# Reordering the loads and the first stage of a two-layer graph network kernel

**Profile.** One profiled execution on the slowest core, in us unless ns is written; L12 is line 12 of the kernel. 1 busy time (PEld: TensorE's weight loads), 2 busy tenths in 40 slices (PEclk: granted clock), 3 DMA queues, 4 the chain that ended last, 5 costly groups with the idle time before them and its releaser, 6 DMA issues.

```text
span 2125.7 us, 57020 instructions
## 1 busy us (share of the span) xinstructions
PE 1905.8 (90%) x17407; PEld 1612.4 (76%) x17408; DVE 1677.3 (79%) x4502; ACT 1487.0 (70%) x5259; POOL 1510.9 (71%) x1593
## 2 busy tenths in 40 slices
PE   9999899899898898988889989889899899898896
PEld 7787777777787777777777777777777777777776
DVE  5788888888888888887658888888888888888875
ACT  3687777777777777776457777777777777777764
POOL 4677777777777777777247777777777777777761
PEclk6999999999999999999999999999999999999998
DMA  6233333333333333333123333333333333333321
GB/s 185 70 76 75 74 73 76 73 74 75 74 73 74 75 74 73 75 73 74 26 63 77 73 76 73 74 74 75 73 75 74 74 73 76 73 74 74 74 65 39
DMA packets 162759, 158.02 MB, mean 74 GB/s; under 512 B 85699, under 2 KB 136312, under 8 KB 162714
## 3 DMA queue, kind: packets, MB, share of 16 engines
q0 software_dynamic: 75264, 128.55, 25.2%
q1 hardware_dynamic: 83914, 26.36, 5.2%
q10 hardware_dynamic: 3536, 2.52, 0.4%
HBM read 151.19 MB, written 6.10 MB: 74 GB/s over the span
## 4 chain that ended last, share of the span: by engine, by line
DVE 22%; issue 21%; POOL 18%; PE 17%; DMA 16%; ACT 3%; DVEq 2%; POOLq 1%; ACTq 0%; SPq 0%
POOL e_src L364 18%; DMA e_src<-ftab,idx 16%; PE PS L883 9%; DVE msg L702 3%; DVE hot L604 3%; DVE t L675 3%; PE PS L875 3%; DVE p L699 2%; DVE msg L709 2%; DVE hT L659 2%; PE PS L866 2%; DVE msg L701 1%; DVE msg L706 1%; PE PS L933 1%; ACT e_sh L409 1%
## 5 line engine op out<-in xcount | busy, mean ns | idle before, releaser
L364 POOL DMA_INDIRECT e_src<-ftab,idx x1568 | 1483.1, 946 | 515.7 <-issue 471.9
L883 PEld LDWEIGHTS PS<-hot,msg 128*97 128x97 f32 x12544 | 1136.8, 169 | 300.4 <-issue 174.1
L883 PE MATMUL PS<-hot,msg 128*97 128x97 f32 x12544 | 1196.7, 254 | 157.2 <-ACT msg L416 82.1
L416 ACT ACTIVATE msg<-p,sh 128x64 f32<-128x64 f32 x3136 | 790.7, 335 | 407.2 <-DVE p L699 406.9
L409 ACT ACTIVATE e_sh<-e_src,sh 128x160 f32<-128x160 f32 x1568 | 539.7, 416 | 6.5 <-DMA e_src<-ftab,idx 1.0
L667 DVE TENSOR_TENSOR em<-e_src,PS 128x384 f32<-128x384 f32 x392 | 217.0, 554 | 280.3 <-DMA e_src<-ftab,idx 279.2
L875 PE MATMUL PS<-w_sb,hT 64*128 64x192 f32 x3136 | 368.2, 352 | 33.5 <-DVE hT L659 17.1
L875 PEld LDWEIGHTS PS<-w_sb,hT 64*128 64x128 f32 x3136 | 251.9, 188 | 78.6 <-DVE hT L659 32.5
L866 PE MATMUL PS<-es,w_sb 32*128 32x256 f32 x784 | 276.8, 433 | 1.2 <-DVE XY L566 0.7
L393 ACT ACTIVATE sig<-PS 128x256 f32<-128x256 f32 x392 | 144.8, 369 | 145.5 <-PE PS L866 145.4
L675 DVE TENSOR_REDUCE t<-em 128x128 f32<-128x384 f32 x392 | 229.7, 586 | 0.0
(11 more groups left out here) (108 smaller groups left out, 429.7 us busy)
## 6 DMA issues: line engine op xcount, KB each, us to landing
e_src<-ftab,idx POOLq DMA_INDIRECT x1568
es<-es_t SPq DMA_DIRECT2D x196, 64.0 KB
idx<-src_t SPq DMA_DIRECT2D x196, 4.0 KB
sh<-sh_t SPq DMA_DIRECT2D x196, 16.0 KB
ftab<-FT ACTq DMA_DIRECT2D x6, 320.0 KB, 5.0
XY<-x_nodes SPq DMA_DIRECT2D x6, 320.0 KB, 7.6
ftab<-FT SPq DMA_DIRECT2D x6, 320.0 KB, 2.5
nodes_out<-XY SPq DMA_DIRECT2D x6, 320.0 KB
```

What stands on the lines that cost most here:

```text
L364: pool.indirect_dma_start(out=e_src[:, q, u, :], out_offset=None, in_=ftab, in_offset=bass.IndirectOffsetOnAxis(ap=idx[:, half, k:k + 1], ...
L416: ins = act.activation(msg[:, k, u, 1 + m, 0:S0], p1[:, k, u, :], ACT.Copy, scale=sh[:, half, k * U + u, 1 + m:2 + m])
L883: ins = pe.matmul(s_ps(k)[:, c, 0:width], msg[:, k, u, c, :], onehot[:, u, :], start=(u == 0), stop=(u == U - 1))
```

**Timings so far.**

| | us |
|---|---|
| median of 3 runs | 2123.62 (2123.5 to 2124.89) |
| profiled execution, its own time | 2127.61 |
| its span in the trace | 2125.7 |
| PE busy | 1905.8 (90%) |
| DVE busy | 1677.3 (79%) |
| POOL busy (of it gathers, x1568) | 1510.9 (1483.1) |
| ACT busy | 1487.0 (70%) |
| mean granted TensorE clock | 0.971 |

**Computes.**

```python
sc = concat(x0 @ Wsc0, x1 @ Wsc1) * a          # self part, one row per node
f  = concat(x0 @ Wl1_0, x1 @ Wl1_1) * a        # feature table, one row per node
e  = f[edge_src]                               # gather, one row per edge
w  = silu(edge_scalars @ Wfc1) @ Wfc2          # weights of each edge
mid = products of w, e and edge_attr           # messages, 4 x 96 per edge
n  = segment_sum(mid, edge_dst) / count
x  = layernorm(x + sc + alpha(n) * (n @ Wl2) * a)
```

**Patch.** On SyncE's queue only group 0's x columns are loaded ahead of the destinations `rows_i`, and the node rows of x are loaded once ScalarE has evacuated all seven feature groups, instead of one after another from the fifth product on. On ScalarE's queue the node factors `a` are loaded first, and the columns `x_b` come in two pieces, the first with group 0's. VectorE clears its three small tiles and reduces the destinations before its first evacuation, and makes the row tables before its first update of `XY` instead of after the second. TensorE runs three zero products at the start instead of four, and one zero product of half the width (256 columns) before each group of self products.

```diff
--- before.py
+++ after.py
@@ -180,7 +180,7 @@
         s_xtab = sem("s_xtab")
         s_acc0 = sem("s_acc0")
         s_xa = [sem(f"s_xa{g}") for g in range(NG)]
-        s_xb = sem("s_xb")
+        s_xb = [sem(f"s_xb{k}") for k in range(2)]
         s_junk = sem("s_junk")
         s_f0 = sem("s_f0")
         s_f0a = sem("s_f0a")
@@ -253,10 +253,9 @@
                 sp.dma_start(x_a[:, c], x_ta[:, c]).then_inc(s_xa[g], 16)
 
             sp.dma_start(wts[0][:, 0:C_HEAD], wts0[:, 0:C_HEAD]).then_inc(s_whead, 16)
-            for g in range(3):
-                load_x_cols(g)
+            load_x_cols(0)
             sp.dma_start(rows_i[:, :, :], dst_rows).then_inc(s_rows, 16)
-            for g in range(3, NG):
+            for g in range(1, NG):
                 load_x_cols(g)
             sp.dma_start(wts[0][:, C_HEAD:C_END], wts0[:, C_HEAD:C_END]).then_inc(s_wts[0], 16)
 
@@ -303,7 +302,8 @@
             sp.dma_start(more_i[0:1, :], more[:, 1, :]).then_inc(s_tab, 16)
 
             for g in range(NG):
-                sp.wait_ge(s_f0, min(NG, 5 + g))
+                if g == 0:
+                    sp.wait_ge(s_f0a, NG)
                 t = tiles_of(g)
                 sp.dma_start(XY[:, t[0]:t[-1] + 1, :], x_v[:, t[0]:t[-1] + 1, :]).then_inc(s_xld[g], 16)
                 if g == BASE_AT:
@@ -481,11 +481,14 @@
                         self_scaled(j + 3)
                     normed(1, j)
 
-            act.dma_start(x_b[:, :, :, :].rearrange("p g c n -> p (g c n)"), x_tb).then_inc(s_xb, 16)
+            first = GT // 2 * NP
+            flat_b = x_b[:, :, :, :].rearrange("p g c n -> p (g c n)")
             act.dma_start(a_sb[:, :], attr).then_inc(s_attr, 16)
+            act.dma_start(flat_b[:, 0:first], x_tb[:, 0:first]).then_inc(s_xb[0], 16)
 
             act.wait_ge(s_const, 5)
             act.activation(sig[0:CH, 0, 0:1], zero_col[:, :], ACT.Sigmoid)
+            act.dma_start(flat_b[:, first:], x_tb[:, first:]).then_inc(s_xb[1], 16)
             act.wait_ge(s_attr, 16)
             for g in range(NG):
                 act.wait_ge(s_f0, g + 1)
@@ -537,28 +540,46 @@
             vec.memset(p1[:, 0, 0:2, :], 0.0).then_inc(s_junk, 1)
             vec.wait_ge(s_whead, 16)
             scale_products(0)
+            vec.memset(extra_at[:, :], 0)
+            vec.memset(body_row[:, :], 0)
+            vec.memset(zero_f[:, :], 0.0)
             vec.wait_ge(s_attr, 16)
             vec.tensor_scalar(a_ang[:, :], a_sb[:, :], 0.1 / math.sqrt(960), None, ALU.mult)
             vec.tensor_scalar(a_conv[:, :], a_sb[:, :], 1.0 / math.sqrt(960), None, ALU.mult)
             then(vec.tensor_tensor(a2[:, :], a_sb[:, :], a_sb[:, :], ALU.mult))
             then(vec.tensor_scalar(a2[:, :], a2[:, :], 1.0 / 96, None, ALU.mult))
-            vec.memset(extra_at[:, :], 0)
-            vec.memset(body_row[:, :], 0)
-            vec.memset(zero_f[:, :], 0.0)
+            vec.wait_ge(s_rows, 16)
+            vec.tensor_reduce(more[:, 0, :], rows_i[:, :, :], AX.X, ALU.min)
+            then(vec.tensor_reduce(lo_hi[:, 1, :], rows_i[:, :, :], AX.X, ALU.max))
+            then(vec.tensor_tensor(lo_hi[:, 0, :], lo_hi[:, 1, :], more[:, 0, :], ALU.subtract))
+
+            then(vec.tensor_scalar(lo_hi[:, 1, :], lo_hi[:, 0, :], WX - WIN, 0, ALU.add, ALU.max))
+            vec.tensor_scalar(more[:, 1, :], lo_hi[:, 1, :], WX_SHIFT, None, ALU.arith_shift_right).then_inc(s_lohi, 1)
             for g in range(NG):
                 if len(tiles_of(g)) > 1:
                     vec.wait_ge(s_f0, g + 1)
                     for k, i in list(enumerate(tiles_of(g)))[1::2]:
                         ins = vec.tensor_scalar(FT[:, i, :], product_ps(g % 3, k), a_sb[:, i:i + 1], None, ALU.mult)
                     ins.then_inc(s_f0v, 1)
-                if g == 1:
-                    vec.wait_ge(s_rows, 16)
-                    vec.tensor_reduce(more[:, 0, :], rows_i[:, :, :], AX.X, ALU.min)
-                    then(vec.tensor_reduce(lo_hi[:, 1, :], rows_i[:, :, :], AX.X, ALU.max))
-                    then(vec.tensor_tensor(lo_hi[:, 0, :], lo_hi[:, 1, :], more[:, 0, :], ALU.subtract))
-
-                    then(vec.tensor_scalar(lo_hi[:, 1, :], lo_hi[:, 0, :], WX - WIN, 0, ALU.add, ALU.max))
-                    vec.tensor_scalar(more[:, 1, :], lo_hi[:, 1, :], WX_SHIFT, None, ALU.arith_shift_right).then_inc(s_lohi, 1)
+            vec.wait_ge(s_const, 6)
+
+            vec.wait_ge(s_tab, 32)
+            vec.tensor_copy(base_f[:, :], base_i[:, :]).then_inc(s_basef, 1)
+            then(vec.tensor_copy(more_f[:, :], more_i[:, :]))
+            vec.tensor_tensor_scan(extra_at[0:1, 1:NS + 1], more_f[:, :], zero_f[:, :], 0.0, ALU.add,
+                                   ALU.add).then_inc(s_xtab, 1)
+            rows = body_row[0:1, :].rearrange("p (b c) -> p b c", c=8)
+            by_body = base_i[0:1, :].rearrange("p (b q) -> p b q", q=4)
+            extra_by_body = extra_at[0:1, 0:NS].rearrange("p (b q) -> p b q", q=4)
+            vec.tensor_copy(rows[:, 0:NB, 1:4], by_body[:, :, 0:3])
+            vec.tensor_copy(rows[:, 1:NB + 1, 0:1], by_body[:, :, 3:4])
+            vec.wait_ge(s_xtab, 1)
+            vec.tensor_copy(rows[:, 0:NB, 5:6], extra_by_body[:, :, 3:4])
+            vec.tensor_copy(rows[:, 0:NB, 6:7], extra_by_body[:, :, 0:1])
+            vec.tensor_copy(rows[:, 1:NB + 1, 4:5], extra_by_body[:, :, 3:4])
+            vec.tensor_copy(rows[:, 0:NB, 7:8], extra_at[0:1, 4:NS + 4].rearrange("p (b q) -> p b q", q=4)[:, :, 0:1])\
+                .then_inc(s_xtab, 1)
+
             for g in range(NG):
                 vec.wait_ge(s_y0, g + 1)
                 vec.wait_ge(s_xld[g], 16)
@@ -566,26 +587,6 @@
                     ins = vec.scalar_tensor_tensor(out=XY[:, i, :], in0=product_ps((NG + g) % 3, k), scalar=a_sb[:, i:i + 1],
                                                    in1=XY[:, i, :], op0=ALU.mult, op1=ALU.add)
                 ins.then_inc(s_xy0, 1)
-                if g == 1:
-                    vec.wait_ge(s_const, 6)
-
-                    vec.wait_ge(s_tab, 32)
-                    vec.tensor_copy(base_f[:, :], base_i[:, :]).then_inc(s_basef, 1)
-                    then(vec.tensor_copy(more_f[:, :], more_i[:, :]))
-                    vec.tensor_tensor_scan(extra_at[0:1, 1:NS + 1], more_f[:, :], zero_f[:, :], 0.0, ALU.add,
-                                           ALU.add).then_inc(s_xtab, 1)
-                    rows = body_row[0:1, :].rearrange("p (b c) -> p b c", c=8)
-                    by_body = base_i[0:1, :].rearrange("p (b q) -> p b q", q=4)
-                    extra_by_body = extra_at[0:1, 0:NS].rearrange("p (b q) -> p b q", q=4)
-                    vec.tensor_copy(rows[:, 0:NB, 1:4], by_body[:, :, 0:3])
-                    vec.tensor_copy(rows[:, 1:NB + 1, 0:1], by_body[:, :, 3:4])
-                    vec.wait_ge(s_xtab, 1)
-                    vec.tensor_copy(rows[:, 0:NB, 5:6], extra_by_body[:, :, 3:4])
-                    vec.tensor_copy(rows[:, 0:NB, 6:7], extra_by_body[:, :, 0:1])
-                    vec.tensor_copy(rows[:, 1:NB + 1, 4:5], extra_by_body[:, :, 3:4])
-                    vec.tensor_copy(rows[:, 0:NB, 7:8], extra_at[0:1, 4:NS + 4].rearrange("p (b q) -> p b q", q=4)[:, :, 0:1])\
-                        .then_inc(s_xtab, 1)
-
                 if g == BASE_AT:
                     vec.wait_ge(s_bb, 1)
                     vec.wait_ge(s_dst, 16)
@@ -921,19 +922,19 @@
                                 pe.wait_ge(s_xhot[l], v + 1)
                                 sums(k, hot_x[:, :, :], WX).then_inc(s_xscat[l], 1)
 
-            def junk_products(n, bank):
+            def junk_products(n, bank, blocks=4):
 
                 flat = p1[:, 0, 0:2, :].rearrange("p u c -> p (u c)")
                 for _ in range(n):
-                    pe.matmul(PS[:, bank, :].rearrange("p (j c) -> p j c", c=P), flat,
-                              flat.unsqueeze(1).broadcast_to([P, 4, P]), start=True, stop=True)
-
-            def products(l, g, pair, ca, cb, first=False):
+                    pe.matmul(PS[:, bank, 0:P * blocks].rearrange("p (j c) -> p j c", c=P), flat,
+                              flat.unsqueeze(1).broadcast_to([P, blocks, P]), start=True, stop=True)
+
+            def products(l, g, pair, ca, cb, first=None):
                 for k, i in enumerate(tiles_of(g)):
                     pe.matmul(product_ps(pair, k)[:, 0:P], x_a[:, NP * i:NP * i + NP], wts[l][:, ca:ca + P],
                               start=True, stop=True)
-                if first:
-                    pe.wait_ge(s_xb, 16)
+                if first is not None:
+                    pe.wait_ge(s_xb[first], 16)
                 for k, i in enumerate(tiles_of(g)):
                     r = slice(V1 * (k % 2), V1 * (k % 2) + V1)
                     ins = pe.matmul(product_ps(pair, k)[:, P:D], x_b[r, g, k // 2, :], wts[l][r, cb:cb + 32],
@@ -1002,20 +1003,22 @@
                     conv_products(1, j)
 
             pe.wait_ge(s_junk, 1)
```

(6 more changed lines are left out.)

**Effect.** The kernel now needs 0.57% more time.

The changed kernel takes 2135.86 us (median of 11 runs, 2125.14 to 2148.46) against 2123.62 for the kernel before (11 runs, 2122.32 to 2127.30). The ratio is 1.0057 with a 95% interval of 1.0038 to 1.0075: slower by about 0.6%. The profiled executions were 2135.94 and 2127.61 us, with spans of 2134.1 and 2125.7. The two traces thus hold 8.4 us of the 12.2 between the medians; the profiled execution of the kernel before lies 4.0 above its own median, and what the remainder is no trace here shows.

A forecast was written before the change was run, and what follows sets the result against it. Two streams bound the first stage: GpSimd's gathers and the compute side. Compute 8 us earlier and gathers 4.4 plus up to 5.3 of waits gave about 7 us, less 0.5 for later x loads: 2117 us, range 2112 to 2126.

The forecast's parts named there:

- the cost of the early reduction: First evacuations: about 2.8 us of VectorE work holds the fourth feature group about 1.7 us, mostly hidden by ScalarE's pace.
- the loads: Start of layer 0: x loads moved behind the last evacuation, about 20 us, no longer delay the table stores.
- the first gather: GpSimd in layer 0: first gather at 23.5 us instead of 27.93, 4.4 earlier.
- the updates' end: Node-row updates before layer 0's edges: end near 33 us instead of 38.42, 5 earlier.
- a forecast 0.45: Self products on TensorE: zero products add about 0.45 us per group at full clock, half a warm-up product's 0.87.
- The later loads of node rows and the earlier table work: First stage: later loads spare the table stores; table work ahead of updates removes a 1 to 2 us hold at group 3.
- The forecast's rival: Self products: clock still halves, groups cost 3.9 us, updates end near 43 us, time 2128 us; chance of slower 0.18.
- The term that came to nothing: First edge steps of layer 0 at full clock: sums take 2.99 us instead of 4.83, saving about 3 us.

The follow-up runs named there:

- run 2000: Not a run label: "run" is a verb here; the zero products execute 2000 us earlier than the second stop in layer 1's last body.

**Why the prediction was wrong.**

The prediction was a gain of about 7 us, to 2117; the kernel lost 12, and the time lies outside the range.

**The main cause.** TensorE is stopped for 2 to 3.5 us among the first feature products, and behind the stop it runs at half clock. The reduction of the destinations, moved ahead of VectorE's first evacuation, is enough to bring that about. Moved alone, in the kernel before, it made the time 2134.46 us (ratio 1.0044, 1.0027 to 1.0061), nearly all of the changed kernel's loss. TensorE filled three groups of PSUM, idled 2.58 us for VectorE, and was at a granted clock of 0.50 within 1.1 us of going on; the kernel before came to 0.50 only at 17.83 us. The self products began at 23.26 instead of 17.83: 2.2 us of that is the later start of the fourth feature group, 3.2 us the half clock in the groups behind it. The updates of the node rows ended 5.4 us later and layer 0 6.8 us later; the rest of the 8.2 us between the two spans, in the main 1.7 us, came behind layer 1's last addition, and why is open. In the changed kernel with the order of its first loads as before, the loss stayed (2133.71 us, ratio 1.0045, 1.0022 to 1.0068); with the reduction put back as well it was gone (2125.20 us, 1.0005, 0.9994 to 1.0016).

**The step that failed: the cost of the early reduction.** The prediction let it hold the fourth feature group by 1.7 us and hid most of that behind ScalarE's own pace of evacuation and stores. Moved alone, it held that group by 2.2 us, and nothing was hidden: ScalarE has no pace of its own here. Its queue stores a group only when VectorE's half is evacuated too, so ScalarE waited 5.48 us for VectorE before its second group. What the prediction left out is the clock: each feature group then took 2.08 + 1.06 us instead of 1.16 + 0.63. The five kernels with a stop of 2.12 to 3.54 us among the feature products (for VectorE in three, for a load in two) ran the groups behind it at 0.50; the four without one ran them at 1.00. By the Trainium skill, TensorE: Matmul & The Clock Gate, section Part 1: The HAM clock gate, the throttled state is the default and activity releases it. These nine traces agree as to the stops; that the kernel before came to 0.50 at 17.83 us with TensorE busy differs from it, and the cause of that fall stays open.

**The other step that failed: the loads.** The prediction said nothing of the columns' arrival. In the changed kernel itself the stop did not come from VectorE: TensorE was held for 3.33 us by the load of group 1's columns, which landed at 11.1 us, and the clock was at 0.50 when it went on. With the destinations alone moved ahead of the columns, in the kernel before, the wait was 0.54 us and the time did not change (1.0005, 0.9989 to 1.0022); in the changed kernel the second piece of the other column array, 384 KB, is issued right ahead of these columns, and what part of the longer wait is its was not tried alone. The changed kernel thus has two causes for one stop: with the load's taken away, VectorE's takes its place (3.54 us with three groups of columns loaded first, 2139.17 us). Whether the load order with the split, without the early reduction, would cost as much is open.

**Where the mechanism was right.** With loads and reduction put back, the kept parts did what was forecast for them: the first gather at 23.16 us (forecast 23.5), the updates' end at 33.05 (forecast near 33). The zero products between the groups of self products did the second of these: alone in the kernel before they kept the clock at 1.00 and moved the end of the updates from 38.42 to 32.60, and left out of the changed kernel they left the clock at 0.50 and the end at 47.35 instead of 43.20. At full clock a group of self products with its zero product takes 2.08 us instead of 1.65, so one costs 0.43 us, against a forecast 0.45. The later loads of node rows and the earlier table work brought the gather forward, but with them layer 0 ended at 1019.58 us and without them, with the zero products alone, at 1019.59: the earlier gather was worth nothing. The forecast's rival, that the clock halves and updates end near 43, met the number (43.20) by another way: the clock was low in the feature products and recovered in the self products, not the reverse.

**The term that came to nothing.** Some 3 us were expected from first edge steps at full clock. In the kernel whose updates ended at 33.05 us the clock fell again, to 0.50 from 36 to 44 us, where TensorE was busy for 5.92 of the 8 us, and the first sums took 5.20 us. Layer 0 ended 4.80 us early, not 7.

**The cost that was not in the sum: layer 1.** The changed kernel's layer 1 took 996.38 us against 992.53. All five kernels with the zero products take 994.4 to 996.4 us and show a second stop of TensorE, of 2.1 to 2.7 us and with no releaser, in the middle of a step of the last body, behind the loop; the four without take 992.3 to 993.3 and have at most one of 1.01 us there. The zero products run 2000 us earlier, so their work can hardly do this; what is left is that they make TensorE's program longer. The queue that brings the programs carries 29 packets instead of 27 in exactly those five. By the Trainium skill, Runtime: NRT & Kernel Launch, section Instruction fetch mechanics, the program streams in blocks, and a taken branch to one that is not held stops the engine for a DMA; the stops at the loop's exit, 2.9 to 3.4 us in all nine kernels, fit it, though no trace shows the fetch itself. That the second stop is such a block boundary fallen inside the body was argued, and shown only by its coming and going with the length. It is part of why even the two kernels that ended layer 0 4.8 us early (the zero products alone, and loads and reduction put back) measured no gain: 2124.25 and 2125.20 us. In their traces layer 1 takes back 3.3 and 1.9 us, and the spans are 1.7 and 1.8 us shorter than that of the kernel before, whose profiled execution lay 4.0 us above its median. What is left is within the scatter of single executions.

**What to carry to other kernels.**

Before work is moved ahead of an evacuation, count the PSUM groups that TensorE can fill without it: here three, 5 us of work, against a VectorE that was busy or waiting until 13 us. A stop of TensorE is to be priced with its clock: 2.58 us of idle time cost 6.8 us by the end of layer 0 in the kernel before, and in the changed kernel with its first loads as before 2.12 us cost 8.5. And code added ahead of long loops should be judged with the exits of those loops in view, as a gain outside the loops was paid back there, by 1.9 to 3.9 us.

**What the runs showed of the hardware that was not expected.**

- The factors were loaded first, and VectorE had them by 4.45 us instead of 6.86, but its passes over them ended at 9.26 us all the same. They end with GpSimd's memset. The changed kernel's timeline:

```profile
3.74 5.49 POOL L345 MEMSET acc<- 97x6464 f32 x1 [1.84 <-DVE w_sb L530]
...
4.45 4.81 DVE L547 TENSOR_SCALAR a_ang<-a_sb 128x25 f32<-128x25 f32 x1
```

The memset ends at 9.23 and the pass at 9.26; in the kernel before, at 9.61 and 9.64. In all nine kernels the pass ends 0.02 to 0.04 us behind the memset, wherever it began. The Trainium skill, SBUF — State Buffer, section Who interferes with whom, has a port pair that VectorE's two-port passes and GpSimd share, held for a whole instruction; the traces agree. No run without the memset was made.

- A lost clock is not got back at once by zero products under it. In the changed kernel they begin at 27.43 us and the granted clock is 0.50 up to 29.5 us and 1.00 from 30. With three groups of columns first they begin at 24.92, and the granted clock is still 0.51 over 26 to 40 us.

- In the kernel before, with no stop over 0.5 us among its products, the clock fell near 17.8 us just where the products go over to the self weights. With the zero products there it did not; but with the destinations loaded early and no zero products it did not fall there either.
